# One shared-expert chunk moved behind the second batch, and the last chunk gathered tile by tile: a mixture-of-experts layer on one Trainium2 core

**Profile.** One profiled execution on the slowest core, in us unless ns is written; L12 is line 12 of the kernel. 1 busy time (PEld: TensorE's weight loads), 2 busy tenths in 40 slices (PEclk: granted clock), 3 DMA queues, 4 the chain that ended last, 5 costly groups with the idle time before them and its releaser, 6 DMA issues.

```text
span 668.7 us, 13348 instructions
## 1 busy us (share of the span) xinstructions
PE 590.9 (88%) x3456; PEld 472.6 (71%) x3457; DVE 458.5 (69%) x1310; ACT 322.4 (48%) x628; POOL 447.9 (67%) x464
## 2 busy tenths in 40 slices
PE   3976988888879999999989999999999899899950
PEld 2645656665546999999985899999995566466620
DVE  3456598879666789667863467677475789569754
ACT  8563876647543454545542455555542153152411
POOL 1004777777777777777776777777771777777772
PEclk9997999998989999999999899999999899899985
DMA  8962667641113687877745588888865223131121
GB/s 229 356 132 63 150 151 158 147 111 52 52 52 115 195 236 232 230 227 218 221 127 139 165 221 227 228 229 234 225 198 180 56 67 82 52 83 51 52 67 51
DMA packets 124589, 101.32 MB, mean 152 GB/s; under 512 B 15318, under 2 KB 114478, under 8 KB 124078
## 3 DMA queue, kind: packets, MB, share of 16 engines
q1 hardware_dynamic: 63750, 48.41, 27.4%
q0 software_dynamic: 14336, 29.39, 15.2%
q10 hardware_dynamic: 46464, 23.07, 12.0%
HBM read 52.58 MB, written 48.23 MB: 151 GB/s over the span
## 4 chain that ended last, share of the span: by engine, by line
PE 57%; POOL 17%; issue 10%; DVE 5%; ACT 4%; DMA 4%; SPq 2%; POOLq 0%; ACTq 0%; DVEq 0%
PE GU L803 16%; POOL xs_dram L497 12%; PE OT L823 12%; PE XT L792 6%; PE HT L812 6%; POOL arena L502 5%; PE GU L863 2%; PE GU L864 2%; DMA arena<-os_dram,gslots 2%; PE XT L872 2%; PE GU L734 2%; PE GU L735 2%; PE OT L605 1%; PE GU L584 1%; SPq L429 1%
## 5 line engine op out<-in xcount | busy, mean ns | idle before, releaser
L497 POOL DMA_INDIRECT xs_dram<-x1r,slots x224 | 226.5, 1011 | 122.3 <-issue 67.5
L502 POOL DMA_INDIRECT arena<-os_dram,gslots x224 | 219.3, 979 | 85.5 <-issue 72.6
L803 PE MATMUL GU<-wgu_sb,arena 128*128 x704 | 121.6, 316 | 0.1
L803 PEld LDWEIGHTS GU<-wgu_sb,arena 128*128 128x128 f32 x704 | 106.4, 192 | 1.3 <-issue 1.0
L823 PE MATMUL OT<-wd_sb,arena 88*128 x704 | 94.8, 278 | 1.7 <-ACT ol L1077 1.7
L1480 DVE TENSOR_TENSOR mlpw_sb<-GU,mlpw_sb 128x352 f32<-128x352 f32 x88 | 46.1, 524 | 69.8 <-ACT mlpw_sb L1067 63.0
L1077 ACT ACTIVATE ol<-OT 128x512 f32<-128x512 f32 x88 | 52.5, 597 | 82.7 <-PE OT L823 81.8
L823 PEld LDWEIGHTS OT<-wd_sb,arena 88*128 88x128 f32 x704 | 86.0, 193 | 3.4 <-issue 2.5
L1541 DVE SCALAR_TENSOR_TENSOR x_all<-arena,wk,x_all 128x128 f32<-128x128 f32 x224 | 64.1, 344 | 18.2 <-DMA arena<-os_dram,gslots 17.1
L1067 ACT ACTIVATE mlpw_sb<-GU 128x352 f32<-128x352 f32 x88 | 40.8, 463 | 49.4 <-PE GU L803 47.4
L1156 ACT ACTIVATE key<-GU 128x512 f32<-128x512 f32 x44 | 26.3, 597 | 77.6 <-PE GU L864 77.6
(11 more groups left out here) (206 smaller groups left out, 892.9 us busy)
## 6 DMA issues: line engine op xcount, KB each, us to landing
arena<-xs_dram SPq DMA_DIRECT2D x352, 64.0 KB
os_dram<-ol ACTq DMA_DIRECT2D x88, 256.0 KB
xs_dram<-ol SPq DMA_DIRECT2D x16, 512.0 KB
wgu_sb<-wgu_dram SPq DMA_DIRECT2D x1, 5632.0 KB
xs_dram<-x1r,slots POOLq DMA_INDIRECT x224
arena<-os_dram,gslots POOLq DMA_INDIRECT x224
wd_sb<-wd_dram SPq DMA_DIRECT2D x1, 2816.0 KB
x_all<-x_dram SPq DMA_DIRECT2D x8, 256.0 KB, 5.7
```

The lines of the kernel that those rows point to most:

```text
L497: g.indirect_dma_start(out=xs[b], out_offset=bass.IndirectOffsetOnAxis(ap=slots[:, t * K + k:t * K + k + 1], axis=0), in_=x1r[:, t, :], in ...
L502: return g.indirect_dma_start(out=gbuf[:, g_ % 2, t - SETS[g_][0], k, :], out_offset=None, in_=os[batch_of(t)], in_offset=bass.IndirectOff ...
L803: ins = mm(GU[:, 2 * r + i // 2, (i % 2) * 2 * I:(i % 2 + 1) * 2 * I], xg[:, r, i * P:(i + 1) * P], wgu_sb[:, bass.ds(at[i], 2 * I)], star ...
```

**Old kernel.**

| what | value |
|---|---|
| median of three runs | 668.8 us (666.8 to 669.1) |
| the profiled execution | 670.4 us, of it 668.7 us span |
| PE busy | 590.9 us (88%) |
| DVE busy | 458.5 us (69%) |
| POOL busy | 447.9 us (67%) |
| ACT busy | 322.4 us (48%) |
| chain that ended last, by engine | PE 57%, POOL 17%, issue 10%, DVE 5%, ACT 4%, DMA 4% |

**Task.**

```python
def _mlp(x, gw, uw, dw):
    return jax.nn.silu(x @ gw.T) * (x @ uw.T) @ dw.T
rw = _route(x, gate_w, gate_bias)
expert_out = jax.vmap(lambda gw_, uw_, dw_: _mlp(x, gw_, uw_, dw_))(Wg, Wu, Wd)
routed = jnp.einsum('eth,te->th', expert_out, rw)
shared = _mlp(x, Sg, Su, Sd)
out = routed + shared
x = _layernorm(x + out)
```

**Patch.**

`SH_B` goes from 5 to 4: the shared expert of chunk 4 runs after batch 1, not before it. Set 3's adds are spread as three, three and two rounds over chunks 5, 6 and 7. Set 7 (tiles 24 to 27) is gathered and added tile by tile: round k holds choices 0 to 3 or 4 to 7 of one tile. The four adds of a round then write the same tile, so each waits for the one ahead, and POOL waits once, before the set, for all adds up to set 5. The last statistics, roots and stores are split: chunk 7, tiles 24 to 26, and tile 27 by itself.

```diff
-SH_A, SH_B = 2, 5
+SH_A, SH_B = 2, 4
...
+def rows_of(g, k):
+
+    ts = SETS[g]
+    if g < NSET - 1:
+        return [(t, k) for t in ts]
+    return [(ts[k // 2], CT * (k % 2) + i) for i in range(CT)]
...
-ROOTS = ((0, 3), (3, 5), (5, 6), (6, NC))
+ROOTS = ((0, 3 * CT), (3 * CT, 5 * CT), (5 * CT, 6 * CT), (NST, NT), (NST - CT, NST - 1), (NST - 1, NST))
+ROOT_AFTER = (3, 5, 6, 7, 8, 9)
...
-            for n in range(NC):
-                if n < NS:
+            parts = [(n * CT, (n + 1) * CT) for n in range(NS - 1)] + [(NST, NT), (NST - CT, NST - 1), (NST - 1, NST)]
+            for n, (lo, hi) in enumerate(parts):
+                if n < NC:
                     sp.wait_ge(s_out_a, n + 1)
                 else:
                     sp.wait_ge(s_out, 1)
-                sp.dma_start(out_t[:, span(n), :], x_all[:, span(n), :]).then_inc(d_out, 16)
+                sp.dma_start(out_t[:, lo:hi, :], x_all[:, lo:hi, :]).then_inc(d_out, 16)
...
-                    if g_ >= 2:
-
+                    if g_ == NSET - 1:
+                        pool.wait_ge(s_acc, ROWS0[g_ - 1])
+                    elif g_ >= 2:
                         pool.wait_ge(s_acc, ROWS0[g_ - 2] + len(SETS[g_ - 2]) * (k + 1))
...
-                    for t in ts:
-                        gather(g_, t, k).then_inc(d_gat[g_ % 2][k], 16)
+                    for t, kk in rows_of(g_, k):
+                        gather(g_, t, kk).then_inc(d_gat[g_ % 2][k], 16)
...
-                for c in range(ROOTS[r][0], min(ROOTS[r][1], NS)):
-                    for t in tiles(c):
-                        final_norm(t, t % CT == CT - 1)
+                for t in range(*ROOTS[r]):
+                    final_norm(t, t + 1 == ROOTS[r][1])
+            final_root(5)
...
-                for i, t in enumerate(ts):
+                for i, (t, kk) in enumerate(rows_of(g, k)):
+                    if g == NSET - 1 and i:
+                        dve.wait_ge(s_acc, ROWS0[g] + CT * k + i)
+                    elif k and not i:
+                        dve.wait_ge(s_acc, ROWS0[g] + len(SETS[g]) * k)
...
-                    for k in range(UN):
-                        add_round(3, UN * (c - SH_B - 1) + k)
+                    for k in range(3 * (c - SH_B - 1), min(K, 3 * (c - SH_B))):
+                        add_round(3, k)
...
+            last = NSET - 1
             dve.wait_ge(p_dd, NJ)
             v.tensor_copy(silF[:, 0, :], XT[:, :]).then_inc(s_yF, 1)
-            x7 = flat(x_all[:, span(NS), :])
-            add_round(NSET - 1, K - 1)
+            for k in range(done_of[last], K - 2):
+                add_round(last, k)
             dve.wait_ge(p_yF, 1)
-            then(v.tensor_tensor(x7, OT[:, :], flat(x1r[:, span(NS), :]), ALU.add))
+            then(v.tensor_tensor(flat(x_all[:, span(NS), :]), OT[:, :], flat(x1r[:, span(NS), :]), ALU.add))
             mean_variance(tiles(NS))
+            dve.wait_ge(s_acc, ROWS0[last] + CT * (K - 2))
+            mean_variance(tiles(NS - 1)[:-1])
+            inverse_deviation(3)
+            inverse_deviation(4)
+            add_round(last, K - 2)
+            add_round(last, K - 1)
             dve.wait_ge(s_acc, ROWS0[-1])
-            mean_variance(tiles(NS - 1))
-            inverse_deviation(3)
-            normalize_out(tiles(NS))
+            mean_variance(tiles(NS - 1)[-1:])
+            inverse_deviation(5)
+            normalize_out(tiles(NS - 1)[-1:])
```

More of the change, by code:

```diff
@@ L457, in _ @@
                     sp.wait_ge(s_out, 1)
-                sp.dma_start(out_t[:, span(n), :], x_all[:, span(n), :]).then_inc(d_out, 16)
-            sp.wait_ge(d_out, 16 * NC)
+                sp.dma_start(out_t[:, lo:hi, :], x_all[:, lo:hi, :]).then_inc(d_out, 16)
+            sp.wait_ge(d_out, 16 * len(parts))
         @block.gpsimd
@@ L1141, in final_root @@
                 lo, hi = ROOTS[r]
-                act.wait_ge(s_cmv, hi)
-                f(csd[:, 0, lo * CT:hi * CT], cmv[:, lo * CT:hi * CT, 1], ACT.Sqrt,
+                act.wait_ge(s_cmv, ROOT_AFTER[r])
+                f(csd[:, 0, lo:hi], cmv[:, lo:hi, 1], ACT.Sqrt,
                   bias=eps[:, 1:2]).then_inc(s_csd, 1)
@@ L1173, in _ @@
                     n = 2 * (j - at - 2)
-                    if 0 <= n < (hi - lo) * CT:
+                    if 0 <= n < hi - lo:
                         if n == 0:
                             act.wait_ge(s_ncmean, r + 1)
-                        final_norm(lo * CT + n, False)
-                        final_norm(lo * CT + n + 1, n % CT == CT - 2)
+                        final_norm(lo + n, False)
+                        final_norm(lo + n + 1, n % CT == CT - 2)
             nc.scalar.preload_act_table(ACT.Sqrt)
-            for r in range(len(ROOT_AT), len(ROOTS)):
-                final_root(r)
+            final_root(3)
+            final_root(4)
+            for r in (3, 4):
                 act.wait_ge(s_ncmean, r + 1)
-                for c in range(ROOTS[r][0], min(ROOTS[r][1], NS)):
-                    for t in tiles(c):
-                        final_norm(t, t % CT == CT - 1)
+                for t in range(*ROOTS[r]):
+                    final_norm(t, t + 1 == ROOTS[r][1])
+            final_root(5)
         @block.vector
@@ L1532, in add_round @@
             def add_round(g, k):
-                ts = SETS[g]
                 dve.wait_ge(d_gat[g % 2][k], landed(g))
                 if k == 0:
-                    dve.wait_ge(s_res, ts[0] // CT + 1)
-                else:
-                    dve.wait_ge(s_acc, ROWS0[g] + len(ts) * k)
-                for i, t in enumerate(ts):
+                    dve.wait_ge(s_res, SETS[g][0] // CT + 1)
+                for i, (t, kk) in enumerate(rows_of(g, k)):
[3 more added lines that the diff above has]
+                        dve.wait_ge(s_acc, ROWS0[g] + len(SETS[g]) * k)
                     v.scalar_tensor_tensor(
-                        out=x_all[:, t, :], in0=gbuf[:, g % 2, i, k, :], scalar=wk[:, t * K + k:t * K + k + 1],
-                        in1=x_all[:, t, :], op0=ALU.mult, op1=ALU.add).then_inc(s_acc, 1)
+                        out=x_all[:, t, :], in0=gbuf[:, g % 2, t - SETS[g][0], kk, :],
+                        scalar=wk[:, t * K + kk:t * K + kk + 1], in1=x_all[:, t, :], op0=ALU.mult,
+                        op1=ALU.add).then_inc(s_acc, 1)
             taken = [0]
@@ L1559, in inverse_deviation @@
             def inverse_deviation(r):
-                lo, hi = (n * CT for n in ROOTS[r])
+                lo, hi = ROOTS[r]
                 dve.wait_ge(s_csd, r + 1)
```

3 lines of the change are left out of this document (removed).

**Estimate beforehand.** POOL's 112 back-to-back gathers, started once batch 1's stores land, were taken to bound the end. Gathers starting 5.2 us earlier and a finish 4.4 us shorter gave -9.6: from 668.8 to 659.2 us, range 656.8 to 664.0.

**After the run.** Faster: a run takes 1.3% less time than it did.

The changed kernel takes 660.8 us (median of four runs, 658.8 to 661.8), the kernel before beside it 667.8 (666.4 to 669.1). The ratio on record is 0.9874, with a 95% interval of 0.9846 to 0.9903: faster by 1.0 to 1.5%. The forecast was 659.2 with a range of 656.8 to 664.0. The profiled execution is the fastest of the four (658.8 us, span 656.9).

The account below looks back on a forecast made before the run.

Parts of the forecast that it names:

- The moved chunk, -5.2: Between the batches on PE: one shared chunk fewer, so batch 1 and the gathers behind it start 5.2 us earlier.
- First gather 8.8 us behind batch 1's end: POOL after batch 1: stores land near 506.8, first gather near 507.8, with batch 1's shared products at 498.98.
- POOL's earlier work does not get in the way: POOL between batches: its own limit near 503 lies ahead of 507.8, so batch 0's gathers do not eat the gain.
- The stage behind: Dense stage behind the returned chunk: starts near 521 instead of 522.39, worth nothing on the path.
- the two waits near 570: Dense stage, DVE waiting for gathers near 571 and 576: 2.5 us each, to shrink to under 1 us each.
- Chained adds, 1.70: DVE, set 7: a round's four adds wait for one another and take 1.70 us, against 1.14 if independent.
- The finish, -4.4: Behind the last gather: landing, chained adds, one tile's work and one store take 8.74 us against 13.15.
- the number of gathers is the same: POOL, set 7 tile by tile: still 32 gathers, the wait ahead long met, so no change in time was charged.
- The margin, 2.0: DVE near the end: done with round 6 at 650.9, 2.0 us ahead of the last landing at 652.9.
- The finish did not take over: Rival, end of kernel: DVE's list behind the dense stage replaces POOL as bound; 661.0 us, chance 0.14.
- The gathers did start earlier: Denies a rival at batch 1: loads or last stores not earlier, only the finish gains; 664.4 us, chance 0.09.
- longer stretch at the lower clock: Rival, batch 1 on PE: more quads at 1.2 GHz make the kernel slower, 674 at five quads; chance 0.03.

Follow-up runs that it names:

- e1: Kernel before with only chunk 4 moved behind batch 1 and set 3's adds spread over three chunks; 665.3 us, ratio 0.9914.
- the repetition: The changed kernel without any edit, timed and profiled a second time; 662.5 us, ratio 0.9861.
- e4: Changed kernel with a second shared chunk, chunk 3, also moved behind batch 1; 661.6 us, ratio 0.9849.
- e8: Changed kernel with set 7 choice by choice again, second and third dense weight loads held until dense steps 4 and 8; 657.8 us, ratio 0.9821.
- e3: Changed kernel with the second dense weight load issued only after batch 1's last stores have landed; 659.8 us, ratio 0.9839.
- e5: Changed kernel with the second and third dense weight loads held until steps 4 and 8 of the dense stage; 658.3 us, ratio 0.9811.
- e2: Changed kernel with chunk 4 back ahead of batch 1 and set 3's adds as before, keeping the new finish; 668.4 us, ratio 0.9953.

**Why the prediction was right, point by point.**

*The moved chunk, -5.2: right.* e1 measures 5.8 with an interval of 3.7 to 7.9. All of it lies ahead of batch 1's end, and e1 and before differ by 0.4 us behind it. In the first profile the piece gives 6.3, in e1's and the repetition's, which have a stretch at the lower clock as before has, 5.3. The wait for DVE's add stays at 0.78 us, as the earlier trace rows had it. That the loads would be ready holds for one chunk, and e4 shows it does not for two. Even with one it is near: in e8, whose batch 1 starts at 361.71, PE waits 1.12 us for a load at 368.29.

*First gather 8.8 us behind batch 1's end (507.8 for 498.98): right, and up to 1.3 us short.* It is 8.94 and 10.12 us in the two profiles of the changed kernel. That the load at L457 takes part in it I named as competition and did not price; e3 and e5 price it at 4 us (3.9 and 5.0 against the two profiles). The first gather at 504.63 beats my 507.8 only because batch 1 ends at 495.69, by the clock.

*POOL's earlier work does not get in the way: right.* POOL waits 2.06 us at 491.77, for the landing of a round of set 3, and is free at 499.5, 5.2 us ahead of the first gather. Once the load was out of the way (e5) 1.5 us of that were left.

*The stage behind.* The dense stage starts at 517.70, 22.0 us behind batch 1's end, where I had 521 for an end at 498.98: also 22.0. Its waits did not go as said. DVE in order of time in the changed kernel:

```profile
567.95 1.14 DVE L1554 SCALAR_TENSOR_TENSOR x_all<-arena,wk,x_all 128x128 f32<-128x128 f32 x4 [2.60 <-DMA arena<-os_dram,gslots]
...
608.69 1.14 DVE L1554 SCALAR_TENSOR_TENSOR x_all<-arena,wk,x_all 128x128 f32<-128x128 f32 x4 [0.96 <-DMA arena<-os_dram,gslots]
...
635.04 1.52 DVE L1554 SCALAR_TENSOR_TENSOR x_all<-arena,wk,x_all 128x128 f32<-128x128 f32 x4 [2.42 <-DMA arena<-os_dram,gslots]
```

One of the two waits near 570 is left at full size, where I gave both less than 1 us; in the repetition both are left, 2.42 and 1.67. This step of the prediction failed. I had let the landings come 5.2 us earlier and the steps 1.3. But in these rows the dense stage starts 4.7 us earlier than before, the landings 8.4. Counted from there, 3.7 us of slack against two waits that sum to 5.0 should leave 1.3, and 2.60 are left; in the repetition the same sum (landings 3.5 us earlier, steps 1.1) gives 2.6, and 4.1 are left. So these waits shrink by less than the landings gain, and why is not shown. In e5, where the landings are 4 us earlier still, the row's wait is 0.15. None of this reaches the end.

*Chained adds, 1.70: too high.* The round takes 1.51 to 1.55 us; each add lasts 0.35 and starts 0.39 behind the one ahead ((1.51 - 0.35) / 3). My three waits of 0.105 came from rounds of pairs, where the pitch of 0.265 hid the length of the last. The Trainium skill ("VectorE: DVE Perf Modes", The DRAIN you can't avoid) says that the semaphore costs nothing extra; by it the round would take 1.14 us, too low by 0.37. The rows disagree: a semaphore between two adds costs 0.39 - 0.265 = 0.12 us here, since independent adds overlap.

*The finish, -4.4: -4.04 in the profile, -3.2 in e2's time.* Of the 0.37 us, the store took 0.38 more than forecast and the landing 0.22, the adds and the one tile's work 0.23 less. The store's own landing is quick; the list of DMA issues of the changed kernel has for the output:

```profile
out_dram<-x_all SPq DMA_DIRECT2D x7, 256.0 KB, 2.4
...
out_dram<-x_all SPq DMA_DIRECT2D x1, 192.0 KB, 2.7
...
out_dram<-x_all SPq DMA_DIRECT2D x1, 64.0 KB, 1.6
```

and SP's queue in order of time:

```profile
647.24 6.76 SPq L468 DMA_DIRECT2D out_dram<-x_all  x3
```

The last store is issued by 654.00 (647.24 + 6.76), so over 1 us between its landing and the end of the span remains that no row places. The rest of e2's gap is the size of its slower gathers (0.9 us). That the gathers would slow down is what I missed: I wrote that the number of gathers is the same and stopped there.

*The margin, 2.0: 3.13.* DVE was through with round 6 151.8 us behind batch 1's end, where I had 151.9; the last landing came 154.9 us behind it, where I had 153.9. So the margin grew because the gathers were later, not because DVE was faster. *The rivals.* The finish did not take over, and the 660.8 that was measured is not its 661.0: DVE's wait of 3.13 us ahead of the last round excludes it (3.18 in the repetition). The gathers did start earlier. No longer stretch at the lower clock came; the changed kernel had fewer in its profile. The median lies 1.6 us above the forecast, and by its ratio, 0.9874 of the 668.8 us that the forecast started from, 1.2 us above. By the two medians the gain was 7.0 us of the 9.6 forecast, by the ratios 8.4 and 9.3. The terms that went the other way are enough for it: gathers 0.6 to 0.9 us slower, first gather 0.1 to 1.3 us later, finish 0.4 us longer, against a chunk that gave at most some tenths more. How they share it can't be told from runs that spread over 3 us.

**What to carry to other kernels.**

Where one engine (here POOL) sets the end and starts when a stage of another (PE) is done, work that stands ahead of that stage can go behind it, as long as the loads that it covered are ready; the second chunk was one too many. Ask also what the bound engine's start hangs on: here a 1 MB load issued beside the last stores held it back by 4 us, and delaying that load, a change of a few lines, gave 3 to 4 us (ratio 0.9811 to 0.9818 against 0.9861), as much as the whole finish (3.2 in e2). And split a finish where the parts are already complete (chunk 7) before reordering sums to make them so: here the chain that this created took back what it gave.
